# Attention heads on one core: where the pass for the row maxima is split, and which queue loads the first head's keys

**Profile.** How to read it: one execution, slowest core, us unless ns; L and a number is a source line. 1 busy time by engine, 2 the same in 40 slices (tenths; PEclk the granted TensorE clock), 3 DMA queues, 4 the chain that set the end, 5 groups by cost and what they waited for, 6 DMA issues and landing times. The chain is left out here.

```text
span 3141.4 us, 97407 instructions
## 1 busy us (share of the span) xinstructions
PE 2696.3 (86%) x39178; PEld 1511.2 (48%) x39178; DVE 2214.6 (70%) x4425; ACT 1915.4 (61%) x3627; POOL 280.9 (9%) x508
## 2 busy tenths in 40 slices
PE   6799999968999999749157999998579999998495
PEld 4367777642444444333044566665224444443384
DVE  3778878648999999244754899993579999993213
ACT  5266667642788887625533577776527788887112
POOL 2000000021000000001312100000220000000201
PEclk9699999986999999959577899999759999999598
DMA  3462222222111111100003322210131111110243
GB/s 111 99 194 59 71 68 60 78 73 45 43 52 38 38 47 38 47 0 0 0 16 96 97 67 64 63 53 2 62 88 39 47 48 38 38 47 2 80 144 124
DMA packets 120696, 186.58 MB, mean 59 GB/s; under 512 B 32469, under 2 KB 89846, under 8 KB 120330
## 3 DMA queue, kind: packets, MB, share of 16 engines
q1 hardware_dynamic: 113226, 158.83, 17.9%
q10 hardware_dynamic: 5568, 18.02, 2.0%
q0 software_dynamic: 1536, 4.20, 0.4%
HBM read 147.90 MB, written 32.24 MB: 57 GB/s over the span
## 5 line engine op out<-in xcount | busy, mean ns | idle before, releaser
L877 ACT ACTIVATE x1a_probs<-x1a_scores 128x512 f32<-128x512 f32 (+1 forms) x832 | 438.6, 599 | 153.5 <-PE x1a_scores L750 150.7
L877 ACT ACTIVATE x0a_probs<-x0a_scores 128x512 f32<-128x512 f32 (+1 forms) x832 | 438.6, 599 | 152.9 <-PE x0a_scores L750 150.0
L930 DVE TENSOR_REDUCE x0a_max_part<-x0a_ring 128x1 f32<-128x512 f32 x768 | 481.7, 684 | 41.3 <-PE x0a_ring L734 24.5
L930 DVE TENSOR_REDUCE x1a_max_part<-x1a_ring 128x1 f32<-128x512 f32 x768 | 481.6, 684 | 41.4 <-PE x1a_ring L734 25.3
L877 ACT ACTIVATE c_mask<-a0a_scores 128x512 f32<-128x512 f32 (+3 forms) x640 | 322.6, 535 | 190.2 <-PE a0a_scores L758 128.6
L877 ACT ACTIVATE a1a_probs<-a1a_scores 128x512 f32<-128x512 f32 (+3 forms) x640 | 311.6, 535 | 131.8 <-PE a1a_scores L763 77.5
L734 PE MATMUL x1a_ring<-x1a_k_max,x1a_q_max 97*32 97x512 bf16 (+1 forms) x4096 | 344.1, 351 | 30.7 <-DMA x1a_k_max<-x_key_row 30.1
L734 PE MATMUL x0a_ring<-x0a_k_max,x0a_q_max 96*32 96x512 bf16 (+1 forms) x4096 | 343.2, 351 | 19.7 <-DMA x0a_k_max<-kx_parts 19.2
L750 PE MATMUL a0a_scores<-a0a_q_exp,a0a_k_exp 99*32 99x512 bf16 (+3 forms) x2560 | 352.9, 352 | 5.9 <-DMA a0a_q_exp<-a0a_max_row 4.6
L734 PE MATMUL a0a_ring<-a0a_k_max,a0a_q_max 96*32 96x512 bf16 (+3 forms) x2560 | 321.6, 370 | 18.7 <-DMA a0a_band_m<-band_lines 16.0
L750 PE MATMUL x1a_scores<-x1a_q_exp,x1a_k_exp 100*32 100x512 bf16 (+1 forms) x3264 | 323.4, 382 | 9.3 <-DMA x1a_q_exp<-x1a_max_row 4.7
(11 more groups left out here) (360 smaller groups left out, 4113.8 us busy)
## 6 DMA issues: line engine op xcount, KB each, us to landing
e1x_w<-in_L_ffn_W_dram SPq DMA_DIRECT2D x16, 1024.0 KB, 8.3
c_mask<-in_mask_1x1xSxS_ff_dram ACTq DMA_DIRECT2D x4, 3202.0 KB, 22.0
q_parts<-a_parts SPq DMA_DIRECT2D x48, 128.0 KB, 1.8
k_parts<-a_parts SPq DMA_DIRECT2D x48, 128.0 KB, 1.8
a0a_q_max<-q_parts SPq DMA_DIRECT2D x16, 192.0 KB, 3.1
a0a_q_max<-q_parts SPq DMA_DIRECT2D x48, 64.0 KB, 2.7
a0a_q_exp<-q_parts SPq DMA_DIRECT2D x16, 192.0 KB
a0a_q_exp<-q_parts SPq DMA_DIRECT2D x48, 64.0 KB
```

What stands on the lines that cost most here:

```text
L877: act.activation(probs[(b * NG + g) % 2][kt - kts[0]][0:rows, lo:hi], scores[score_bank(n, b)][0:rows, lo - base:hi - base], ACT.Exp).then ...
L930: dve.tensor_reduce(max_part[:, at, c:c + 1], bank[:, 0:w], op=ALU.max, axis=AX.X).then_inc(emptied, 1)
```

**Old kernel.**

| what | value |
|---|---|
| median of 3 runs | 3140.34 us (3139.98 to 3141.88) |
| profiled execution, own time | 3143.18 us |
| its span | 3141.4 us |
| TensorE / VectorE / ScalarE / GpSimd busy | 86% / 70% / 61% / 9% |
| first unit to last row copy, a0a | 94.7 to 575.1 us |
| the same, x0a | 712.5 to 1273.8 us |
| the same, a1a | 1712.2 to 2127.6 us |
| the same, x1a | 2289.1 to 2850.7 us |
| first row copy of a0a, x0a, a1a, x1a | 128.2, 755.6, 1745.8, 2332.1 us |

**Computes.**

```python
scores = jnp.einsum('bhid,bhjd->bhij', q, k) + rel[:, dist][None]      # first layer, causal
attn = jax.nn.softmax(jnp.where(causal, scores, -jnp.inf), axis=-1)
y = jnp.einsum('bhij,bhjd->bhid', attn, v)
...
logits = jnp.einsum('bhqd,bhkd->bhqk', qh, kh) / sqrt(16) + mask * -1e9  # first layer, cross
...
dots = jnp.where(causal, jnp.einsum('bhid,bhjd->bhij', q, k) * scale, -jnp.inf)  # second layer, causal
...
attn = jnp.where(padding_mask[:, None, None, :], jnp.einsum('bihd,bjhd->bhij', q, k), -jnp.inf)  # second, cross
p = jax.nn.softmax(attn, axis=-1)
```

**Patch.** Two thresholds and one queue.

The first diff line moves both thresholds: SWITCH from 4 to 6 (causal) and from 8 to 9 (cross), and with it TURN from 6 to 8 and from 10 to 11. The `split`, worked out from SWITCH, falls from 23 to 16 units in a causal stage and from 20 to 16 in a cross stage. Those 7 and 4 units of head 1 leave the prologue and come in head 0, and each later head shifts its share between late and early in the same way; head 14, which has only late units, takes 7 and 4 units more. The rest of the diff has SyncE issue the loads of head 0's keys, which ScalarE's queue issued.

```diff
-    SWITCH = 4 if causal else 8
+    SWITCH = 6 if causal else 9
     TURN = SWITCH + 2
...
                 def load_exp(h, b):
                     at_least(sp, scored, (h - 1) * NC)
                     side(sp, q_exp[b], q_dram, (0, 1, 0), head_in[b], h)
-                    if known(h) > 0:
-                        side(sp, k_exp[b], k_dram, (1, 2, 2), head_in[b], h)
+                    side(sp, k_exp[b], k_dram, (1, 2, 2), head_in[b], h)
...
                     side(sp, q_max[b], q_dram, (0, 1, 0), max_in[b], h)
-                    if known(h) > 0:
-                        side(sp, k_max[b], k_dram, (1, 2, 2), max_in[b], h)
+                    side(sp, k_max[b], k_dram, (1, 2, 2), max_in[b], h)
...
-                side(act, k_max[0], k_dram, (1, 2, 2), max_in[0], 0)
-                side(act, k_exp[0], k_dram, (1, 2, 2), head_in[0], 0)
                 per_head(body_and_loads)(act)
```

**Estimate beforehand.** VectorE was taken to bound the prologues and TensorE the heads; 3140.3 - 12.5 (prologues) + 5 (head 14) + 40 (stalls) = 3173 us. The prediction was 3172 us, between 3153 and 3188.

**Effect.** Slower: a run takes 0.67% more time than it did.

| | before | changed |
|---|---|---|
| median, us | 3140.16 (3135.94 to 3141.88, 4 runs) | 3161.65 (3154.11 to 3165.20, 4 runs) |
| span of the profiled execution, us | 3141.4 | 3152.3 |

The ratio is 1.0067, with a 95% interval of 1.0050 to 1.0083: slower by 21 us.

What follows compares the result with a forecast made beforehand.

Steps and rivals of the forecast that it cites:

- Which engine limits the heads: Inside the heads TensorE bounds, streaming without gaps; in the prologues VectorE does.
- the way out that the prediction left open: Stall at head starts doesn't show, rows landing earlier or TensorE catching up: 3133 us; faster by over 0.2% got 0.09.
- The wait's size: Cross stages, each next head's start: rows at 1038.37 against first score at 1037.03, so TensorE stalls 1.3 us.
- the term of 40 us: TensorE's stalls of 1.3 us at thirty head starts in the two cross stages, 40 us added.
- The shorter prologues: Units leaving VectorE's path save 3.8 us per causal and 2.5 us per cross prologue, about 12.5 us over four stages.
- The units that head 14 takes up: Head 14 gets 22 units back, hidden for VectorE, some 0.22 us of TensorE each: about 5 us added.
- The queue of the first head's keys: The queue change for the first head's key loads was counted as nothing.
- The causal stages: Work behind the later turn, 5.2 us in a1a, covers the 4.1 us needed: no stall, or a small one.
- The sum: Whole kernel: 3140.3 - 12.5 + 5 + 40 = 3173 us; slower by over 0.2% was given 0.87.

**Why the prediction was right, and where its terms missed.**

**The main cause.** In the cross stages the changed kernel turns the next head's maxima one key tile later, behind the twelfth of thirteen instead of the eleventh. From VectorE's copy of the turned maxima to the first score that can use them pass 3.3 us of DMA, and what TensorE has left to do there is one last key tile, while it had two. So TensorE stands still for 1.1 us at the start of 15 heads in each of two stages, 33.3 us in the trace, and each time the first score starts 0.09 us after the last of the DMAs has landed. With only that position put back in the changed kernel the time fell from 3161.65 to 3125.91 us; with only that position moved in the old kernel it rose from 3140.68 to 3179.66. Either way one key tile costs 36 to 39 us, more than the whole measured loss of 21 us; everything else in the change, which is the changed kernel with the cross stages' turn in its old place against the old kernel, is a gain of 14.8 us.

**Which engine limits the heads: right.** The prediction took TensorE as streaming without gaps in the heads, so that its wait is lost and not made up. The heads of the two cross stages grew by 17.2 and 15.6 us in the trace, for 16.9 and 16.4 us of waits. So the way out that the prediction left open, rows that land over a microsecond earlier in mid-stage or a wait that is made up, did not come: the rows were 0.1 us earlier, and with the turn alone moved a head of x0a took 35.7 us, 1.1 us more than before.

**The wait's size: right in kind, too large by a fifth.** It was worked out as 1.3 us, from 3.40 us between copy and first score as read in a prologue. In mid-stage the same way takes 3.28 us, and the waits average 1.1 us: 33 us by the trace instead of 40. By the times, the turn put back in the changed kernel gives 35.7 us and the turn moved alone in the old one 39.0, so in the timed runs the term of 40 us was too large by 1 to 4 us. One row was also misread. The next head's first score was put at 1037.03 us in the timeline of the first cross stage, but this row of the kernel before holds its first matmul already:

```profile
1036.59 0.45 PE L750 MATMUL x0a_scores<-x0a_q_exp,x0a_k_exp 99*32 99x512 bf16 x4
```

Three of the four are the last tile's, and the fourth, at 1036.65 in the single records, is the next head's; at 1037.03 start its other three. With the copy at 1032.36 and 3.28 us for the way, the room was therefore 1.0 us for the first matmul and 1.4 for the others, and the forecast of 1.3 us, which used 1037.03, owes some of its nearness to luck.

**The shorter prologues: right.** Foretold were 3.8 us in each causal and 2.5 in each cross prologue, 12.5 us in sum; the four stretches from first unit to first score shrank by 3.8, 2.4, 3.7 and 2.4 us, 12.3 in sum. (The working took 0.62 us for a cross unit; the nine in 5.75 us that it was read from are 0.64 each, and 0.6 was measured.)

**The units that head 14 takes up: somewhat too large.** Some 5 us were foretold for it. From output to output the stretch with head 14's added units took 1.2 and 0.9 us longer in the causal stages and 0.4 in each cross stage (31.5 against 31.1 us, with the turn back in its place), 2.9 us in sum. What the prediction had no term for is that most other heads of the second causal stage took 26.0 us instead of 25.8, some 2.5 us together; the cause of that stays open.

**The queue of the first head's keys: wrong.** It was counted as nothing and is worth 5.8 us (3134.85 against 3140.68 us with it alone). Before, ScalarE's queue sent for the first head's keys for the maxima and at once for its keys for the scores, while SyncE sent for the first head's queries and then the second head's. The second of each pair isn't needed by the first unit, but was under way while the first unit's own loads were. With everything on SyncE in the order of need the first unit comes 1.4 to 1.6 us sooner after the first load in each stage (that change alone), though in the first cross stage the last key load that it needs is sent for 1.8 us later. The timelines of the first cross stage have it so (start us, us), first the kernel before:

```profile
705.35 0.34 SPq L658 DMA_DIRECT2D x0a_q_max<-q_parts  x1
705.37 0.37 ACTq L658 DMA_DIRECT2D x0a_k_max<-kx_parts  x1
705.75 1.34 SPq L660 DMA_DIRECT2D x0a_q_max<-q_parts  x3
705.76 1.40 ACTq L660 DMA_DIRECT2D x0a_k_max<-kx_parts  x3
707.13 0.42 SPq L658 DMA_DIRECT2D x0a_q_max<-q_parts  x1
707.19 0.44 ACTq L658 DMA_DIRECT2D x0a_k_exp<-kx_parts  x1
...
712.50 1.04 PE L734 MATMUL x0a_ring<-x0a_k_max,x0a_q_max 96*32 96x512 bf16 x8 [19.16 <-DMA x0a_k_max<-kx_parts]
```

and the changed one:

```profile
698.02 0.34 SPq L658 DMA_DIRECT2D x0a_q_max<-q_parts  x1
698.41 1.34 SPq L660 DMA_DIRECT2D x0a_q_max<-q_parts  x3
699.79 0.42 SPq L658 DMA_DIRECT2D x0a_k_max<-kx_parts  x1
700.25 1.35 SPq L660 DMA_DIRECT2D x0a_k_max<-kx_parts  x3
701.64 0.42 SPq L658 DMA_DIRECT2D x0a_q_max<-q_parts  x1
...
703.92 12.23 PE L732 MATMUL x0a_ring<-x0a_k_max,x0a_q_max 96*32 96x512 bf16 x112 [17.74 <-DMA x0a_k_max<-kx_parts]
```

In both the first eight loads are the first head's. Before, the last of them was issued at 706.72 and landed 5.7 us later; in the changed kernel it was issued at 701.18 and landed 2.7 us later (the profile gives out landings in the order of issue). That the loads compete is read from these landings, not isolated: queue and order changed together. The Trainium skill, page DMA: Bandwidth & Descriptors, section "Issuing engines are not separate DMA queues", says that DMAs started by different engines run on the same 16 DMA engines and interleave, and that starting them from several engines saves only the time to start them. The trace agrees so far as a second issuing engine brought no earlier landing here: 7.2 us to the first unit with two, 5.9 with one.

**The causal stages: right.** No wait was foretold, or a small one; their turn moved by two key tiles and left enough work behind it (in the second causal stage 5.7 us from the copy to the next head's first score, where 3.3 are needed), and the new split in the causal stages alone made the kernel 5.0 us faster.

**The sum.** The moved turn costs 35.7 us; against it stand 5.8 us from the loads, 5.0 from the causal split, and by difference 4.0 from the cross split without its turn, which no run has alone (14.8 - 5.8 - 5.0). Since the 4.0 is a remainder, these terms add up to 3161.65 - 3140.68 = 21.0 us by the way they were made, and that is no check of them. A check of the remainder is the trace: the cross prologues are 4.8 us shorter and head 14 is 0.8 us longer, which leaves 4.0. The prediction had +32: it came out high because it gave the loads nothing and charged the wait and head 14 a few microseconds too much.

**What to carry to other kernels.**

When a threshold moves work from a prologue into a loop, look for what hangs on the same threshold: here the point where a result is sent off was tied to it, and a gain once per stage was paid for with a wait once per head. Take the time from that point to its user (copy to first use, 3.3 us), and the work that the bounding engine still has behind it (one key tile less is 2.6 us less); if the room is 1.0 to 1.4 us, as here, the point cannot move by a whole tile. And try to send for what is needed first before anything that is needed later, even where a second queue is free; here that was worth 5.8 us.

**What the runs showed of the hardware.**

A second queue for the first loads didn't bring them sooner. One queue in the order of need took 5.8 to 7.5 us to the first unit where two queues took 7.2 to 9.1 us. The last load that the first unit of the first cross stage needs landed 2.7 us after its issue with one queue and 5.7 us with two. A DMA of the turned maxima, of 4 KB, mostly landed 1.7 to 1.8 us after its issue, and the score that waited for it started 0.09 us after the landing. That wait stood in the profile without its releaser (as "issue") thirty times, where the same wait at a stage's start was named as the DMA's; the landing times name it, and moving the turn alone brought it about.
